# Attention and lookup FFN on one core: six pieces of batch 0's work given other places between its two score stages

## The chip, the cores and the metric

The kernel runs on one core of a Trainium2 chip. The metric is the device time of one execution in microseconds; the kernel before takes 795.89 us (median of three runs, 795.85 to 796.12). One more execution was recorded by the profiler, and the profile below is from it.

## The reference

For each of four batches of 512 rows (512 wide) the layer adds a cross attention over 512 context rows (16 heads of 32) and then an FFN whose three weight matrices are given as indices into a table of 16 numbers. The first 496 context rows and the last 16 have projections, norms and softmaxes of their own, and the two results are added.

```python
def block(x, ctx, p):
    y = layernorm(x)
    q = ln(heads(y @ Wq + bq), qn_w, qn_b)
    k, v = ln(heads(ctx[:, :-16] @ Wk + bk), kn_w, kn_b), heads(ctx[:, :-16] @ Wv + bv)
    kd, vd = split(heads(ctx[:, -16:] @ Wkv_dca + bkv_dca)); kd = ln(kd, kn_dca_w, kn_dca_b)
    a = softmax(q @ k.T * 32**-0.5) @ v + softmax(q @ kd.T * 32**-0.5) @ vd
    x = x + a @ Wo + bo
    y = layernorm(x)
    gate, up = y @ lut[gate_idx].T, y @ lut[up_idx].T          # 1376 wide
    return x + (silu(gate) * up) @ lut[down_idx].T
```

## The kernel before

Five queues run beside each other, each in the order in which its code is written: TensorE (PE), VectorE (DVE), ScalarE (ACT), GpSimd (POOL) and the DMA queue of SyncE (SP). They wait for each other by semaphores alone, so the order of the code is the order of the work. Matrix products are taken as three f16 products of a high half and a low half of each operand; for a weight, ACT makes the high half and DVE the low half.

A batch has two score stages. In the first, 32 steps (slots 10 to 41; `S_ONE` is 10), PE makes the scores of two heads for 128 queries, DVE takes the maxima (L1607), and ACT exponentiates and sums (L1106). Between the stages the logarithms of the sums are needed (slots 42 `S_SUM`, 43 `S_SHIFT` and 44): DVE finishes the 16 extra keys of the last query tile (`dca_top`, `dca_shift` L1397, `dca_sum` L1401), ACT exponentiates them (L1153), loads the logarithm's table and takes it (L1116, L1121), DVE forms the shifts (L1628 to L1635, which counts `c_set`), PE transposes them (L2183), and DVE copies them out (L1638, `aug_set`). In the second stage, 16 steps (slots 45 to 60; `S_TWO` is 45), PE makes transposed scores of four heads with the shift added (L2195, then L2201), ACT exponentiates them into probabilities (L1140), and PE multiplies with the values (L2227). Batches 1 to 3 split the probabilities of three steps in four; batch 0 does not.

During batch 0 the FFN weights are also made from their indices, in 33 chunks, and this is the work that the change touches:

- POOL converts a block's indices (`convert`, L678 and L679: 11 blocks), SP stores them and loads each chunk back four times replicated (`store_idx`, `load_rep`).
- DVE makes the selecting bits of a chunk in two instructions (`one_hot`, L1228), PE looks them up with 32 matmuls (`look_up`, L1899: 16 for the high half, then 16 for the low half).
- ACT copies the high half out (`lookup_out`, L893, counts `l_out`) and DVE the low half (`low_out`, L1237, counts `l_free`).

The PSUM banks of these halves are shared by turns: the high half of chunk 15 goes where the low half of chunk 14 lay and so waits for `low_out(14)`; from chunk 16 on each half has a bank of its own and waits for the same half of the chunk before. In the first stage two banks are also shared with 12 early projections for the next batches (`EARLY`; L1827), which ACT copies out (`early_out`, L933). The last, number 11, goes through v_early[3] to the DRAM tensor v_next (`values_away`, L523 on SP), and the exponential of slot 46 waits until all such stores have landed (`v_out`).

In the second stage a slot's PE order is: transposed scores of the slot, values of the slot before, one `look_up`. In slot 45 it looks up chunk 15, in 46 chunk 16, in 47 chunk 17. DVE's slot 45 is `one_hot(17)`, `low_out(15)`, and the moments of the next batch's first tile (L1289 to L1294); its slot 46 is that tile's standardising (L1299, behind POOL's L707), `one_hot(18)`, `low_out(16)`. A `one_hot(c)` waits until PE has read the bits of chunk c-2.

`Wo` is staged in `st_o`, its four high halves are made on ACT in the first stage, and DVE makes the four low halves (L1674) in slot 44; PE first reads them in batch 1.

Of the kernel before, what the change touches and what calls it, by code (L numbers as in the profile page):

```python
# [25 lines left out]
G = H * HD // P  # L26
HG = P // HD
NU = 2 * T
NQ = T * G
NS = 2 * NQ  # L30
NR = 2 * G * T
IT = -(-INTER // P)
# [33 lines left out]
def block_at(it):  # L66

    return it * BLOCK - (2 * KQ * (P - LAST) if it > SHORT else 0)
# [19 lines left out]
S_SHIFT = S_SUM + 1  # L88
S_TWO = S_SHIFT + 2
# [33 lines left out]
EARLY_FROM = 4  # L123
EARLY = [("v", t) for t in range(T)] + [("k", t) for t in (1, 2, 3, 0)] + [("w", t) for t in range(T)]
# [23 lines left out]
def lookups_in(slot):  # L148

    return range(LOOKUP_FROM[slot], LOOKUP_FROM[slot] + LOOKUPS[slot]) if slot in LOOKUPS else ()  # L150
# [84 lines left out]
def xattn_ffn(nc, A, out):  # L235
    nc.disable_value_cache = True
    ctx = ExitStack()
    with ctx:
# [184 lines left out]
        s = {n: ctx.enter_context(nc.semaphore(n)) for n in names}  # L423
# [208 lines left out]
        def _(pool):  # L632
# [7 lines left out]
            def link(ins):  # L640
                n[0] += 1
                ins.then_inc(s["pool_chain"], 1)
                pool.wait_ge(s["pool_chain"], n[0])
# [27 lines left out]

            def convert(it, chunks=0):
                lo, hi = block_at(it), block_at(it + 1)
                if chunks:
                    pool.wait_ge(s["oh_set"], NJ * chunks)
                pool.wait_ge(s[f"idx_in{it % STAGES}"], 32 * (it // STAGES + 1) + (48 if it % STAGES == SHORT else 0))
                staged = l_idx[it % STAGES][:, 0:hi - lo]
                link(pool.tensor_scalar(staged, staged, F32_BIAS, F32_ONE, ALU.add, ALU.mult))  # L678
                pool.tensor_copy(wf_hi[:, lo:hi].bitcast(U16), staged.bitcast(F32)).then_inc(s["idx_16"], 1)  # L679
# [83 lines left out]
            def core(a, before, between, nxt, prev):  # L763
# [9 lines left out]
                if prev is None:  # L773
                    rstd(0)
                    convert(0)
                    for u in range(1, len(units)):
                        rstd(u)
                    convert(1)
                    low_half(a, 7, 0)
                    convert(2, 1)  # L780
                    context_low(2)
                    low_half(a, 8, 2)
# [98 lines left out]
        def _(act):  # L881
# [8 lines left out]
            def lookup_out(c):  # L890
                lo, hi = CHUNKS[c]
                act.wait_ge(s["l_hi"], c + 1)
                act.activation(wf_hi[:, lo:hi], ps[:, shared_bank("hi", c), 0:hi - lo], ACT.Copy, scale=1.0 / BIT_VALUE).then_inc(s["l_out"], 1)  # L893
# [27 lines left out]
            def context_hi(bt, raw, dst):  # L921
                act.wait_ge(s["ctx_in"], nth(bt, 16, 16))
                act.activation(dst[0].rearrange("p k s -> p (k s)"), raw, ACT.Copy).then_inc(s["cT_hi"], 1)

            def early_out(e):
                kind, t = EARLY[e]
                if kind in "vw":
                    act.wait_ge(s["v_done"], nth_value((0 if kind == "v" else 1, 1), t + 1))
                    if kind == "w":
                        act.wait_ge(s["v_out"], 16 * T)  # L930
                    elif t == 2:
                        act.wait_ge(s["tr_lo"], len(UNITS_0))
                    act.activation(v_early[t], ps[:, shared_bank("early", e), :], ACT.Copy, scale=1.0 / WS).then_inc(s["v_evac"], 1)  # L933
                else:
                    act.wait_ge(s["k_done"], e - T + 1)
                    act.activation(k_early[t], ps[:, shared_bank("early", e), :], ACT.Copy).then_inc(s["k_evac"], 1)
# [225 lines left out]
            def prepare(slot):  # L1162
                if slot in (S_ONE + 4, S_ONE + 6, S_ONE + 8, S_ONE + 10):
                    g = (slot - S_ONE) // 2 - 2
                    act.wait_ge(s["wo_in"], 16)
                    act.activation(wo[0][:, g, :], st_o[:, g * D:(g + 1) * D], ACT.Copy, scale=WS).then_inc(s["wo_hi"], 1)
                if slot == S_ONE + 1:
                    context_hi((0, 1), ctx_early, cT_early)
                if slot == S_ONE + 13:
                    act.wait_ge(s["c2_in"], 16)  # L1170
                    act.activation(cT_second[0].rearrange("p k s -> p (k s)"), ctx_early, ACT.Copy).then_inc(s["c2_hi"], 1)
                if S_ONE <= slot < S_SUM:
                    for c in lookups_in(slot):
                        if 0 <= c - EARLY_FROM < len(EARLY):
                            early_out(c - EARLY_FROM)
                        if c < NQ - 1:
                            lookup_out(c)
                if slot >= S_TWO:
                    for c in lookups_in(slot):
                        lookup_out(c - 2)  # L1180

            core((0, 0), prepare, (0, 1), None)

            def ffn_of(f):
# [21 lines left out]
        def _(dve):  # L1206
# [10 lines left out]
            def one_hot(c, halves=range(NJ)):  # L1217
                lo, hi = CHUNKS[c]
                n_ = NR4 * (hi - lo)
                dve.wait_ge(s[f"rep_in{c % REPS}"], 16 * NR4 * (c // REPS + 1))  # L1220
                if c == 0:
                    dve.wait_ge(s["j_set"], 1)
                elif c == 1:
                    dve.wait_ge(s["ps1"], T)
                for q in halves:
                    if c >= 2:
                        dve.wait_ge(s["oh_used"], NJ * (c - 2) + q + 1)
                    dve.tensor_scalar(l_oh[NJ * (c % 2) + q][:, 0:n_], l_rep[c % REPS][:, 0:n_], l_j[:, q:q + 1], BIT_MASK,  # L1228
                                      (ALU.logical_shift_left, ALU.logical_shift_right)[q], ALU.bitwise_and).then_inc(s["oh_set"], 1)

            def low_out(c):
                lo, hi = CHUNKS[c]
                dve.wait_ge(s["oh_used"], NJ * (c + 1))
                for i, at_ in enumerate(idx_at):
                    if lo < at_ + 2 * STEP and hi > at_:
                        dve.wait_ge(s["idx_16"], max(it + 1 for it in range(IT) if it % STAGES == i))
                dve.tensor_scalar(wf_lo[:, lo:hi], ps[:, shared_bank("lo", c), 0:hi - lo], 1.0 / BIT_VALUE, None, ALU.mult).then_inc(s["l_free"], 1)  # L1237
# [435 lines left out]
            def low(dst, src, hi):  # L1673
                return dve.scalar_tensor_tensor(out=dst, in0=src, scalar=WS, in1=hi, op0=ALU.mult, op1=ALU.subtract)  # L1674
# [96 lines left out]
                dve.tensor_scalar(bvs[:, :], bvs[:, :], PS, None, ALU.mult).then_inc(s["bvs_set"], 1)  # L1771

            def prepare(slot):
                if slot == S_SHIFT + 1:
                    dve.wait_ge(s["wo_hi"], G)
                    for g in range(G):
                        low(wo[1][:, g, :], st_o[:, g * D:(g + 1) * D], wo[0][:, g, :]).then_inc(s["wo_lo"], 1)
                if slot == S_SUM:
                    one_hot(NQ - 1, (1,))
                for c in lookups_in(slot):  # L1780
                    if c < NCH - 1:
                        one_hot(c, (0,) if c == NQ - 1 else range(NJ))
                    if slot < S_SUM - 1 and c:
                        low_out(c - 1)
                    if slot >= S_SHIFT + 1:
                        low_out(c - 2)

            core((0, 0), prepare, (0, 1), None)

            def ffn_of(f):  # L1790
# [544 lines left out]
```

## Time and profile before

| | |
|---|---|
| Median of 3 runs | 795.89 us |
| Profiled execution | 793.83 us |
| Its span (first to last instruction) | 792.0 us |
| PE busy | 743.5 us, 94% |
| DVE busy | 594.5 us, 75% |
| ACT busy | 480.8 us, 61% |
| POOL busy | 311.8 us, 39% |
| PE's mean granted clock | 0.991 of full speed |

The profiled execution's time is its span and 1.83 us around it. Times in the rows are microseconds from the span's start. A row of the timeline has start, duration, engine, line, operation, output and input with their sizes, and how many instructions run together; in square brackets stands the idle time of that engine just ahead of it and what ended it. A record of DVE or POOL begins when the engine takes the instruction up, so time in which it is held up counts as its duration. Buffer numbers are left out: `wf_lo` may be its part that holds staged indices, and `arena` holds most tiles.

### The profile page before, as it was taken

The numbers are of one execution on the slowest core, as the hardware profiler recorded it, in microseconds if no ns is written. First come the engines' busy times: TensorE is split into PE (matmuls) and PEld (weight loads), VectorE is DVE, ScalarE is ACT, GpSimd is POOL, SyncE is SP. The second block draws the span as 40 slices with busy tenths as digits, with TensorE's granted clock in tenths as the row PEclk, the third lists the DMA queues.
The fourth block names the chain that finished last, engine by engine and source line by source line (L and its number), as shares of the span: only waits on it lengthen the run. The fifth ranks groups of instructions, "written<-read, shape, count | busy, mean of one in ns | idle before, by whom it ended". The sixth has DMA issues, their size and how long they took to land.

```text
span 792.0 us, 15297 instructions
## 1 busy us (share of the span) xinstructions
PE 743.5 (94%) x6025; PEld 309.8 (39%) x6025; DVE 594.5 (75%) x1039; ACT 480.8 (61%) x976; POOL 311.8 (39%) x310
## 2 busy tenths in 40 slices
PE   3877796999999999999999999999999999999998
PEld 1332232333443333334543333335433333365445
DVE  8979999677787996896879979858599957563221
ACT  3588888577456986672658866635489856511100
POOL 5996433001755443124855421235635300114320
PEclk9999998899999999999999999999999999999999
DMA  8739998586330000321400002222000000100001
GB/s 257 189 105 280 280 277 236 141 199 139 112 81 9 1 1 28 82 55 60 127 2 2 1 1 72 67 76 54 2 1 2 1 27 29 42 13 1 1 14 40
DMA packets 75911, 61.52 MB, mean 78 GB/s; under 512 B 34944, under 2 KB 62336, under 8 KB 75584
## 3 DMA queue, kind: packets, MB, share of 16 engines
q1 hardware_dynamic: 75056, 60.29, 28.3%
q8 instruction: 47, 0.77, 0.4%
q10 hardware_dynamic: 784, 0.26, 0.2%
q14 instruction: 24, 0.20, 0.1%
HBM read 43.55 MB, written 10.55 MB: 68 GB/s over the span
## 4 chain that ended last, share of the span: by engine, by line
PE 71%; DVE 15%; issue 4%; POOL 4%; ACT 3%; DMA 2%; SPq 0%; DVEq 0%; POOLq 0%
PE ps L1827 46%; PE ps L2195 6%; PE ps L2166 5%; PE ps L1899 4%; PE ps L2221 4%; PE ps L2227 3%; POOL hrstd L771 2%; DVE arena L1228 2%; PE ps L2201 2%; ACT ps L1106 2%; DMA wf_lo<-in_idx 1%; DVE nmax L1607 1%; DVE stat L1289 1%; PE ps L2062 1%; DVE arena L1326 1%
## 5 line engine op out<-in xcount | busy, mean ns | idle before, releaser
L1827 PE MATMUL ps<-arena,wf_hi 128*128 128x512 f16 (+1 forms) x704 | 201.5, 370 | 0.8 <-DVE arena L1249 0.8
L1106 ACT ACTIVATE ps<-ps,nmax 128x496 f32<-128x496 f32 x256 | 166.2, 652 | 23.3 <-DVE nmax L1612 23.3
L1140 ACT ACTIVATE arena<-ps 128x1024 f32<-128x1024 f32 x128 | 124.2, 1022 | 73.9 <-PE ps L2201 73.6
L1827 PE MATMUL ps<-arena,wf_lo 128*128 128x512 f16 (+1 forms) x352 | 130.1, 370 | 0.0
L1649 DVE TENSOR_TENSOR arena<-arena 128x1024 f16<-128x1024 f32 x72 | 94.1, 1362 | 29.8 <-ACT arena L1140 29.2
L1827 PE MATMUL ps<-wf_hi,arena 128*128 128x512 f16 (+3 forms) x374 | 114.9, 368 | 0.6 <-DVE arena L1253 0.6
L771 POOL TENSOR_TENSOR hrstd<-hvar,mhalf 128x16 f32<-128x16 f32 (+1 forms) x33 | 98.2, 2988 | 39.9 <-DVE hvar L1359 39.7
L1827 PEld LDWEIGHTS ps<-arena,wf_hi 128*128 128x128 f16 x704 | 64.6, 98 | 83.9 <-issue 20.5
L707 POOL TENSOR_TENSOR xrstd<-xvar,mhalf 128x1 f32<-128x1 f32 x32 | 31.5, 985 | 140.0 <-DVE xvar L1294 140.0
L1899 PE MATMUL ps<-arena,wf_lo 128*32 128x512 fp8e4 (+1 forms) x1056 | 65.2, 387 | 10.9 <-DVE wf_lo L1237 9.1
L1827 PE MATMUL ps<-wf_lo,arena 128*128 128x512 f16 (+3 forms) x187 | 68.5, 367 | 0.0
L1613 DVE TENSOR_REDUCE nmax<-ps 128x1 f32<-128x496 f32 x96 | 63.8, 665 | 0.0
L1612 DVE TENSOR_REDUCE nmax<-ps 128x1 f32<-128x496 f32 x96 | 63.8, 665 | 0.0
L1228 DVE TENSOR_SCALAR arena<-arena,wf_lo 128x2048 uint16<-128x2048 uint16 (+1 forms) x66 | 53.7, 853 | 11.0 <-PE ps L1899 10.6
L2166 PE MATMUL ps<-arena 32*128 32x512 f16 x768 | 53.5, 382 | 6.8 <-ACT ps L1106 5.2
L638 POOL TENSOR_TENSOR idle<-mhalf 128x1 f32<-128x1 f32 x44 | 9.3, 210 | 126.9 <-DVE arena L1267 117.7
L1827 PEld LDWEIGHTS ps<-wf_hi,arena 128*128 128x128 f16 (+1 forms) x374 | 36.3, 97 | 55.6 <-issue 21.0
L904 ACT ACTIVATE arena<-ps 128x512 f32<-128x512 f32 x40 | 23.8, 595 | 53.6 <-PE ps L1827 53.6
L2195 PE MATMUL ps<-arena 32*128 32x512 f16 x768 | 53.5, 382 | 0.0
L1106 ACT ACTIVATION_READ_ACCUMULATOR ps<-ps,nmax 128x1 f32 x256 | 53.5, 209 | 0.0
L1253 DVE SCALAR_TENSOR_TENSOR arena<-arena,ps 128x512 f32<-128x512 f32 x40 | 27.3, 683 | 34.4 <-ACT arena L904 34.4
L702 POOL TENSOR_TENSOR arena<-arena 128x512 f16<-128x512 f32 (+1 forms) x44 | 50.8, 1154 | 3.7
(171 smaller groups left out, 1142.3 us busy)
## 6 DMA issues: line engine op xcount, KB each, us to landing
arena<-bits SPq DMA_DIRECT2D x124, 128.0 KB, 3.7
arena<-in_x SPq DMA_DIRECT2D x32, 256.0 KB, 3.0
wf_lo<-in_idx SPq DMA_DIRECT2D x10, 512.0 KB, 5.3
bits<-wf_hi SPq DMA_DIRECT2D x10, 384.0 KB, 6.2
out<-arena SPq DMA_DIRECT2D x15, 256.0 KB, 2.1
wf_lo<-in_idx SPq DMA_DIRECT2D x11, 256.0 KB, 8.8
arena<-in_ctxT SPq DMA_DIRECT2D x5, 512.0 KB, 3.8
v_next<-arena SPq DMA_DIRECT2D x8, 256.0 KB, 6.7
```

Source lines behind the costliest of these rows:

```text
L702: pool.tensor_tensor(hT[1][0:m, k, :], sg[it % 2][0:m, :], hT[0][0:m, k, :], ALU.subtract).then_inc(s["h_lo"], 1)
L771: pool.tensor_tensor(hrstd[0:n_, u % 2, :], hvar[0:n_, u % 2, :], mhalf[0:n_, :], ALU.pow).then_inc(s["hrstd_set"], 1)
L1106: last = act.activation(sc, sc, ACT.Exp, bias=nmax[:, 0, t, h:h + 1], accum_out=den[:, 0, t, h:h + 1])
L1140: act.activation(probs[n_ % 2][:, 2 * p:2 * p + 2, :], ps[:, bank:bank + 2, :], ACT.Exp).then_inc(s["probs_set"], 1)
L1228: dve.tensor_scalar(l_oh[NJ * (c % 2) + q][:, 0:n_], l_rep[c % REPS][:, 0:n_], l_j[:, q:q + 1], BIT_MASK, (ALU.logical_shift_left, ALU.log ...
L1612: dve.tensor_reduce(nmax[:, 0, t, 2 * p:2 * p + 1], sc[:, 0:1, DCA:S], AX_X, ALU.max, negate=True).then_inc(s["max_set"], 1)
L1613: dve.tensor_reduce(nmax[:, 0, t, 2 * p + 1:2 * p + 2], sc[:, 1:2, DCA:S], AX_X, ALU.max, negate=True)\
L1649: dve.tensor_tensor(p_lo[n_ % 2][:, pair, :], probs[n_ % 2][:, pair, :], p_hi[n_ % 2][:, pair, :], ALU.subtract).then_inc(s["probs_lo"], 1)
L1827: last = pe.matmul(dst, l, r, start=(first and i == 0), stop=(stop and i == len(todo) - 1))
L1899: last = pe.matmul(ps[g * 32:(g + 1) * 32, bank, 0:w], l_c[a_][:, NJ * e + q, :], bits[:, e, g * w:(g + 1) * w], start=(q == 0 and e == 0) ...
L2166: last = pe.matmul(ps[:, pair_bank(m + j // 2) + j % 2, :], qT[x_][of_head(j), g, cols], kT[y_][of_head(j), g, :], start=(k == 0), stop=(k ...
L2195: pe.matmul(ps[:, SC + j, :], kT[x_][of_head(j), g, cols], qT[y_][of_head(j), g, :], start=(k == 0), stop=False)
```

## The change

Six things of batch 0 get other places; no instruction is added or left out, and PE's and SP's orders stay as they are.

1. DVE's `low_out(14)` moves from the end of slot 44 to slot 42, ahead of `dca_sum`.
2. DVE's second half of `one_hot(15)` (the "pass") moves from slot 42 to slot 43, behind `dca_sum`.
3. ACT's `early_out(11)` moves from slot 41 to slot 44, behind the logarithm.
4. POOL's last `convert(10)` waits for `c_set`, which it did not.
5. Of `Wo`'s four low halves DVE makes two in slot 45, ahead of `one_hot(17)`, and two in slot 46, behind the standardising and ahead of `one_hot(18)`.
6. So DVE's `one_hot(16)` follows `aug_set`'s copy directly in slot 44.

```diff
             def convert(it, chunks=0):
                 lo, hi = block_at(it), block_at(it + 1)
+                if it == IT - 1:
+                    pool.wait_ge(s["c_set"], 1)
                 if chunks:
...
                 if S_ONE <= slot < S_SUM:
                     for c in lookups_in(slot):
-                        if 0 <= c - EARLY_FROM < len(EARLY):
+                        if 0 <= c - EARLY_FROM < len(EARLY) - 1:
                             early_out(c - EARLY_FROM)
                         if c < NQ - 1:
                             lookup_out(c)
+                if slot == S_SHIFT + 1:
+                    early_out(len(EARLY) - 1)
...
             def prepare(slot):
-                if slot == S_SHIFT + 1:
+                if slot in (S_TWO, S_TWO + 1):
                     dve.wait_ge(s["wo_hi"], G)
-                    for g in range(G):
+                    for g in range(slot - S_TWO, G, 2):
                         low(wo[1][:, g, :], st_o[:, g * D:(g + 1) * D], wo[0][:, g, :]).then_inc(s["wo_lo"], 1)
                 if slot == S_SUM:
+                    low_out(NQ - 2)
+                if slot == S_SHIFT:
                     one_hot(NQ - 1, (1,))
                 for c in lookups_in(slot):
                     if c < NCH - 1:
                         one_hot(c, (0,) if c == NQ - 1 else range(NJ))
                     if slot < S_SUM - 1 and c:
                         low_out(c - 1)
-                    if slot >= S_SHIFT + 1:
+                    if slot >= S_TWO:
                         low_out(c - 2)
```

DVE's order from the second half of `one_hot(15)` to the end of slot 44, before (the `wf_lo<-ps` row is `low_out(14)`, the two rows `arena<-arena,wf_lo` ahead of it are `one_hot(16)`):

```order
L1228 TENSOR_SCALAR arena<-arena,wf_lo 128x2048 [waits oh_used,rep_in0]
L1401 TENSOR_REDUCE den<-arena 128x16 [waits ed_set]
L1628 TENSOR_TENSOR shift<-nmax,den 128x128 [waits ln_set]
L1630 TENSOR_TENSOR caug<-nmax,den 128x16x4 x2
L1635 TENSOR_TENSOR caug<-shift,caug 128x16x4 [waits c_hi,shift_set]
L1635 TENSOR_TENSOR caug<-shift,caug 128x16x4
L1638 COPY arena<-ps 128x512 [waits aug_ps]
L1674 SCALAR_TENSOR_TENSOR wo<-arena,wo 128x512 [waits wo_hi]
L1674 SCALAR_TENSOR_TENSOR wo<-arena,wo 128x512 x3
L1228 TENSOR_SCALAR arena<-arena,wf_lo 128x2048 [waits oh_used,rep_in1]
L1228 TENSOR_SCALAR arena<-arena,wf_lo 128x2048 [waits oh_used]
L1237 TENSOR_SCALAR wf_lo<-ps 128x512 [waits oh_used]
```

and the same stretch now, with the lines of the changed file:

```order
L1241 TENSOR_SCALAR wf_lo<-ps 128x512 [waits oh_used]
L1405 TENSOR_REDUCE den<-arena 128x16 [waits ed_set]
L1232 TENSOR_SCALAR arena<-arena,wf_lo 128x2048 [waits oh_used,rep_in0]
L1632 TENSOR_TENSOR shift<-nmax,den 128x128 [waits ln_set]
L1634 TENSOR_TENSOR caug<-nmax,den 128x16x4 x2
L1639 TENSOR_TENSOR caug<-shift,caug 128x16x4 [waits c_hi,shift_set]
L1639 TENSOR_TENSOR caug<-shift,caug 128x16x4
L1642 COPY arena<-ps 128x512 [waits aug_ps]
L1232 TENSOR_SCALAR arena<-arena,wf_lo 128x2048 [waits oh_used,rep_in1]
L1232 TENSOR_SCALAR arena<-arena,wf_lo 128x2048 [waits oh_used]
L1678 SCALAR_TENSOR_TENSOR wo<-arena,wo 128x512 [waits wo_hi]
L1678 SCALAR_TENSOR_TENSOR wo<-arena,wo 128x512
```

`low_out(14)` went from the end of the stretch to its start, the pass of chunk 15 went behind the sum, and the last two rows are already slot 45.

DVE's slot 46, from slot 45's `low_out(15)` on, before:

```order
L1237 TENSOR_SCALAR wf_lo<-ps 128x512 [waits oh_used]
L1289 BN_STATS stat<-arena 128x6 [waits x_in0]
L1210 MEMSET idle 128x1 [waits stat1]
L1292 BN_AGGR mv<-stat 128x2
L1294 TENSOR_SCALAR xvar<-mv 128x1 [waits mean1]
L1299 TENSOR_SCALAR arena<-arena,mv,xrstd 128x512 [waits rstd1]
L1228 TENSOR_SCALAR arena<-arena,wf_lo 128x2048 [waits oh_used,rep_in0]
L1228 TENSOR_SCALAR arena<-arena,wf_lo 128x2048 [waits oh_used]
L1237 TENSOR_SCALAR wf_lo<-ps 128x512 [waits oh_used]
```

and now:

```order
L1241 TENSOR_SCALAR wf_lo<-ps 128x512 [waits oh_used]
L1293 BN_STATS stat<-arena 128x6 [waits x_in0]
L1214 MEMSET idle 128x1 [waits stat1]
L1296 BN_AGGR mv<-stat 128x2
L1298 TENSOR_SCALAR xvar<-mv 128x1 [waits mean1]
L1303 TENSOR_SCALAR arena<-arena,mv,xrstd 128x512 [waits rstd1]
L1678 SCALAR_TENSOR_TENSOR wo<-arena,wo 128x512 [waits wo_hi]
L1678 SCALAR_TENSOR_TENSOR wo<-arena,wo 128x512
L1232 TENSOR_SCALAR arena<-arena,wf_lo 128x2048 [waits oh_used,rep_in0]
L1232 TENSOR_SCALAR arena<-arena,wf_lo 128x2048 [waits oh_used]
L1241 TENSOR_SCALAR wf_lo<-ps 128x512 [waits oh_used]
```

Two halves of `Wo` now stand ahead of `one_hot(18)` and of `low_out(16)`, the last row.

ACT's order at the end of the first stage, before (L933 is `early_out(11)`):

```order
L1106 ACTIVATE ps,den<-ps,nmax 128x496 [waits max_set] x2
L933 ACTIVATE arena<-ps 128x512 [waits v_out,v_done]
L1153 ACTIVATE arena<-arena 128x256 [waits sd_set]
L1116 ACT_TABLE_LOAD
L1116 ACTIVATE warm<-arena 128x1 [waits S_exp]
L1121 ACTIVATE den<-den 128x128 [waits bvs_set,den_set]
L1140 ACT_TABLE_LOAD
```

and now:

```order
L1108 ACTIVATE ps,den<-ps,nmax 128x496 [waits max_set] x2
L1155 ACTIVATE arena<-arena 128x256 [waits sd_set]
L1118 ACT_TABLE_LOAD
L1118 ACTIVATE warm<-arena 128x1 [waits S_exp]
L1123 ACTIVATE den<-den 128x128 [waits bvs_set,den_set]
L935 ACTIVATE arena<-ps 128x512 [waits v_out,v_done]
L1142 ACT_TABLE_LOAD
```

`early_out(11)` stands behind the logarithm and ahead of the load of the exponential's table.

## Rows read from the trace of the kernel before

**Rows 1.** Windows: busy us (x count) of PE, PEld, DVE, ACT, POOL; PE clock, DMA share, GB/s.

```profile
129.20:134.60 5.40, 0.03 (x1) 0.02 (x1) 4.75 (x9) 5.08 (x10) 2.71 (x2) 0.82 0.60 207
...
134.60:137.10 2.50, 2.41 (x20) 0.78 (x20) 1.86 (x4) 0.04 (x1) 0.00 (x0) 0.50 0.76 215
...
143.30:199.00 55.70, 55.49 (x844) 21.15 (x844) 40.98 (x74) 41.50 (x54) 6.25 (x6) 1.00 0.66 162
```

**Rows 2.** The chain that ended last, from 134 us: start, us, what.

```profile
135.58 2.49 DVE wo L1674 x4
138.06 1.33 DVE arena L1228 x2
139.39 0.61 DVE wf_lo L1237
...
140.05 3.29 PE ps L1899 x31
```

**Rows 3.** Timeline, end of the first stage to the logarithm.

```profile
128.77 1.60 POOL L678 TENSOR_SCALAR wf_lo<-wf_lo 128x1536 int32<-128x1536 int32 x1 [4.72 <-DMA wf_lo<-in_idx]
...
129.59 1.06 DVE L1397 TENSOR_TENSOR arena<-arena,nmax 128x256 f32<-128x256 f32 x1
...
130.26 0.64 ACT L933 ACTIVATE arena<-ps 128x512 f32<-128x512 f32 x1
130.44 1.53 POOL L679 CAST wf_hi<-wf_lo 128x1536 uint16<-128x1536 f32 x1
130.57 1.95 DVE L1228 TENSOR_SCALAR arena<-arena,wf_lo 128x2048 uint16<-128x2048 uint16 x1
130.74 0.46 ACT L1153 ACTIVATE arena<-arena 128x256 f32<-128x256 f32 x1
131.22 1.28 ACT L1116 ACT_TABLE_LOAD   x1
...
132.88 0.31 ACT L1121 ACTIVATE den<-den 128x128 f32<-128x128 f32 x1 [0.16 <-DVE den L1401]
```

**Rows 4.** Two lines of DVE, whole run: duration ns min/median/max, first and last start.

```profile
L1397 DVE TENSOR_TENSOR arena<-arena,nmax x4: 424/426/1061, 129.6 to 629.6; 128x256 f32<-128x256 f32 x4
...
L1237 DVE TENSOR_SCALAR wf_lo<-ps x33: 546/682/692, 63.4 to 213.7; 128x512 f16<-128x512 f32 x31, 128x384 f16<-128x384 f32 x2
```

**Rows 5.** Timeline, from the shifts to the first exponential of the second stage.

```profile
134.38 0.43 SPq L523 DMA_DIRECT2D v_next<-arena  x1
...
134.61 0.58 PE L2183 MATMUL ps<-ident_h,caug 128*128 128x128 f16 x4 [5.38 <-DVE caug L1635]
...
135.13 1.47 PE L2195 MATMUL ps<-arena 32*128 32x512 f16 x12
135.24 0.42 DVE L1638 COPY arena<-ps 128x512 f16<-128x512 f16 x1 [0.77 <-PE ps L2183]
...
136.39 0.64 PE L2201 MATMUL ps<-arena 32*128 32x512 f16 x4
137.06 1.94 ACT L1140 ACTIVATE arena<-ps 128x1024 f32<-128x1024 f32 x2 [2.57 <-PE ps L2201]
```

**Rows 6.** Timeline, slots 45 to 47.

```profile
142.92 1.42 DVE L1228 TENSOR_SCALAR arena<-arena,wf_lo 128x2048 uint16<-128x2048 uint16 x2 [2.93 <-PE ps L1899]
143.27 0.83 PE L2195 MATMUL ps<-arena 32*128 32x512 f16 x12
...
144.35 1.94 ACT L1140 ACTIVATE arena<-ps 128x1024 f32<-128x1024 f32 x2 [1.76 <-PE ps L2201]
...
147.08 1.41 DVE L1228 TENSOR_SCALAR arena<-arena,wf_lo 128x2048 uint16<-128x2048 uint16 x2
148.41 0.69 DVE L1237 TENSOR_SCALAR wf_lo<-ps 128x512 f16<-128x512 f32 x1
148.83 1.91 PE L1899 MATMUL ps<-arena,wf_lo 128*32 128x512 fp8e4 x32
```

**Rows 7.** The stores to v_next, eight of them.

```profile
DMA to landing us min/median/max: 3.0/6.7/7.4
```

## The prediction

> **What bounds the kernel now.** I read the windows of batch 0 first. From 143.3 to 199.0 us PE is busy 55.49 of 55.70 us at full clock, and DVE and ACT have room (40.98 and 41.50): the second stage is PE's, and what PE starts earlier it ends earlier. Ahead of it stands a hole: from 129.2 to 134.6 PE does 0.03 us of work, and the granted clock of the next stretch reads 0.50, the 1.2 GHz level [rows 1]. The chain of waits says what fills it: DVE's four low halves of Wo (2.49 us), one_hot(16) (1.33) and low_out(14) (0.61), and only then, at 140.05, PE's look_up(15) in 3.29 us [rows 2]. PE had ended the shift part of its scores at 136.39 + 0.64 = 137.03 [rows 5], so it stood 3.02 us for low_out(14), whose data had been there since slot 41. The timelines give the two places that matter: the path to the logarithm [rows 3] and slots 45 to 47 [rows 6].
>
> All times below are on the trace's axis. The profiled execution took 793.83 us, 2.06 less than the median of the runs shown; a gain worked out in it is taken off the median.
>
> **Path to the logarithm.** Before, ACT put early_out(11) (from 130.26, 0.64) between the last exponential of the stage and that of the extra keys, which so began at 130.74; POOL's first instruction of convert(10) held DVE's shift L1397 up, 1.06 us against 0.43 in the other batches [rows 3, 4]; and POOL's second made the pass of chunk 15 last 1.95 us (130.57 to 132.52), behind which the sum of the extra keys waited: the logarithm began at 132.88, with 0.16 us of waiting for that sum [rows 3]. Now:
> - L1397 ends at 129.59 + 0.43 = 130.02, low_out(14) takes 0.69 (the like row of chunk 16 [rows 6]) to 130.71. The extra keys' exponential begins at about 130.28 and ends 0.46 later, at 130.74. So low_out(14) is hidden by it; without that cover it would cost at most 0.69 on a sum that has slack.
> - The sum, some 0.4 us, ends at 131.2. The table load begins at 130.76 instead of 131.22, and without the 0.16 the logarithm can begin at 132.88 - 0.16 - 0.46 = 132.26: 0.62 earlier. ACT sets it, not the sum.
> - The pass, 0.74 without POOL, runs from 131.2 to 131.9 beside the table load. SP's next load waits for it and so starts no later than before.
> - early_out(11) runs behind the logarithm to 133.2; the exponential's table (1.28, as the logarithm's [rows 3]) is in by 134.5, and the first exponential comes at 136.4. Cover: 1.9 us.
>
> So shifts, transposes and scores move by 0.6: transposes 134.0, copy L1638 134.64 to 135.06, last shift matmuls end at 136.4, first exponentials 136.45 to 138.4 [rows 5]. PE's own twelve L2195, at half clock 1.47 us, stay the later of the two things that L2201 waits for.
>
> **look_up(15).** With low_out(14) long done, PE goes on at 136.4 instead of 140.05. I keep the half clock, since the hole of 129.2 to 134.0 is nearly as long: 3.29 us, to 139.7. Slot 46's scores, at 143.27 before [rows 6], could then start at 139.7: 3.6 us. At full clock (1.91 us, as look_up(17) [rows 6]) it would be 138.4.
>
> **What is late next: DVE.** convert(10) now starts at c_set, about 133.9, and lies beside one_hot(16). The rows show strict turns: the pass taken up at 130.57 ended 0.55 us after POOL's instruction ended (130.44 + 1.53 = 131.97, then 132.52) [rows 3]. By turns here: POOL's L678 to 135.45; first half of one_hot(16) to 136.0; POOL's L679 to 137.5; second half to 138.0; then slot 45's two Wo halves (2.49 / 2 = 1.25 [rows 2]) to 139.25. one_hot(17) also needs look_up(15), which released it 0.42 us ahead of its end (142.92 against 140.05 + 3.29 = 143.34): 139.3. So D, its start, is about 139.25 instead of 142.92, from both sides.
>
> From D on, DVE's slots 45 and 46 run as before plus the two Wo halves: 147.08 - 142.92 = 4.16 to where one_hot(18) stood, 1.25 for the halves, 1.33 to low_out(16), 0.69 for it, 0.04 to PE: D + 7.47 [rows 2, 6]. That is 146.72. PE's low half of look_up(17) needs it; the half began at 148.83 + 1.91 / 2 = 149.8 before, and without DVE it could begin at 146.2. So PE stands half a microsecond there, and the gain that is left is 149.8 - (D + 7.47) = 142.3 - D = **3.05 us**. From there one_hot(19) waits for PE again, as the 2.93 us of idle ahead of one_hot(17) did [rows 6], and DVE has some 14 us of room in the stage [rows 1]: one stall, not one per slot. The same 3.05 goes through to the end.
>
> Bounds. If turns with POOL cost nothing and the clock comes back, D is 138.1 at best: gain 4.2; with PE at full clock all the way 4.6. If the copy L1638, which never lay beside POOL in the trace, must wait for both POOL instructions (133.9 + 1.60 + 1.53 = 137.0), it ends at 137.3, look_up(15) runs from 138.2 to 141.5, D is 141.1 and the gain 1.2. I take no hold for the copy: the nearest row is low_out, which reads PSUM too, and none of its 33 instances took over 0.692 us, though most lie in the stretch of POOL's converts [rows 4]; both ends stay in the range. Below nothing DVE can't fall by this, since no instruction is added.
>
> The Trainium skill (SBUF — State Buffer, "Who interferes with whom") says that DVE and GpSimd share one pair of ports under an exclusive lock, held for a whole instruction by whichever starts first, for DVE instructions in a two-port mode or with two SBUF inputs. The rows of L1397 and the pass agree, with 1.06 for 0.43 and 0.55 us behind POOL's end. The rule speaks against moving convert(10) next to one_hot(16), and the turns above are that price. It would leave the copy, one PSUM input, free, and it would hold up the Wo halves, two SBUF inputs, only until POOL's end at 137.5, which is over by then: the sum is the same by it.
>
> **Rivals.**
> A. The forecast: D near 139.25, gain 2.4 to 3.8, 792.8. Chance 0.56.
> B. POOL's port decides: POOL takes both its instructions in a row ahead of the copy or of one_hot(16). For it: the 1.95 us pass. Against it: turns everywhere else. The copy's case above gives 1.2, one_hot(16) alone behind both about 2.4; near 1.5, 794.4. Chance 0.18.
> C. The clock comes back, or never drops, and POOL's turns are short: 4.2, 791.7. For it: the hole shrinks by 0.6 us and PE works on from 134.0 without the 3 us pause. Against it: DVE's D, which a faster PE does not move. Chance 0.15.
> D. The change does not do what it says: another condition of look_up(15) (early_out(11) frees the bank of its low half, or chunk 15's bits) comes as late as low_out(14) did. Both are over by 133.2 in the sum, so only the 0.6 ahead and nothing of the 3 would be left: 795.3. Chance 0.05.
> E. The other side: the last store to v_next. It follows early_out(11), whose copy now ends at 133.2 instead of 130.9; SP has the load of chunk 18 ahead of it, so the issue comes at about 133.8 (134.38 before [rows 5]). ACT's exponential of slot 46 waits for its landing. It is wanted at about 140.8; the eight stores took 3.0 to 7.4 us [rows 7], so it lands at 136.8 to 141.2. It costs from 7.0 us on, and the kernel gets slower only from a landing past 144.35, where that exponential began before [rows 6], a store of 10.5 us. At 12.5 us: 146.3, 2 us slower, 797.9. Chance 0.06, with it the mishaps that I don't see.
>
> **Numbers.** What can be told from no change is 0.2%, 1.6 us. Faster by more: A, C and a part of B, 0.80. Within: the rest of B, D, part of E, 0.14. Slower: 0.06. The predicted time is 795.89 - 3.05 = 792.8. The range 791.2 to 794.8 takes in gains of 1.1 to 4.7: A, C and most of B.
>
> **What would show it.** The logarithm 0.6 us earlier against the end of the stage's exponentials; PE's L1899 directly behind L2201 with no idle; POOL's two L680/L681 beside one_hot(16), whose two halves then last about 1 and 2 us; one_hot(17) some 3.7 us earlier; a PE idle of about 0.5 us behind low_out(16) in look_up(17), and none like it later. It is wrong if PE waits ahead of look_up(15) again, if ACT's exponential of slot 46 waits for a store, if the stall on DVE returns in each slot, or if the gain at 199 us is not that at the end.

## The result and the profile after

| | before | changed |
|---|---|---|
| Median, first set of runs | 795.94 us (6 runs) | 791.75 us (6 runs) |
| Ratio, 95% interval | | 0.9942 (0.9921 to 0.9963) |
| Median, second set | 796.00 us (10 runs) | 791.35 us (6 runs) |
| Ratio, 95% interval | | 0.9941 (0.9927 to 0.9955) |
| Profiled execution, span | 793.83, 792.0 us | 791.07, 789.2 us |

The changed kernel is 4.2 and 4.65 us faster by the medians; the intervals of the two ratios stand for 2.9 to 6.3 and 3.6 to 5.8 us. 792.8 was forecast, a gain of 3.05.

The timeline of the changed kernel, columns as in [rows 3]; L1108 is the last exponential of the first stage, L1401 the shift of the extra keys, L1241 `low_out`, L1232 `one_hot`, L1905 `look_up`, L2201 a slot's scores:

```profile
130.10 0.42 DVE L1401 TENSOR_TENSOR arena<-arena,nmax 128x256 f32<-128x256 f32 x1
130.12 0.68 ACT L1108 ACTIVATE ps<-ps,nmax 128x496 f32<-128x496 f32 x1
130.44 0.68 DVE L1241 TENSOR_SCALAR wf_lo<-ps 128x512 f16<-128x512 f32 x1
...
130.77 0.46 ACT L1155 ACTIVATE arena<-arena 128x256 f32<-128x256 f32 x1
131.25 1.28 ACT L1118 ACT_TABLE_LOAD   x1
...
131.60 0.74 DVE L1232 TENSOR_SCALAR arena<-arena,wf_lo 128x2048 uint16<-128x2048 uint16 x1
...
132.65 0.29 ACT L1123 ACTIVATE den<-den 128x128 f32<-128x128 f32 x1
...
134.21 0.43 SPq L523 DMA_DIRECT2D v_next<-arena  x1
134.31 1.47 POOL L680 TENSOR_SCALAR wf_lo<-wf_lo 128x1536 int32<-128x1536 int32 x1 [9.75 <-DVE caug L1639]
...
134.99 0.42 DVE L1642 COPY arena<-ps 128x512 f16<-128x512 f16 x1 [0.77 <-PE ps L2189]
...
135.34 2.86 DVE L1232 TENSOR_SCALAR arena<-arena,wf_lo 128x2048 uint16<-128x2048 uint16 x2
...
135.85 1.80 POOL L681 CAST wf_hi<-wf_lo 128x1536 uint16<-128x1536 f32 x1
136.14 0.64 PE L2207 MATMUL ps<-arena 32*128 32x512 f16 x4
...
136.71 3.41 PE L1905 MATMUL ps<-arena,wf_lo 128*32 128x512 fp8e4 x32
...
138.12 1.28 DVE L1678 SCALAR_TENSOR_TENSOR wo<-arena,wo 128x512 f16<-128x512 f32 x2
...
139.59 1.42 DVE L1232 TENSOR_SCALAR arena<-arena,wf_lo 128x2048 uint16<-128x2048 uint16 x2 [0.19 <-PE ps L1905]
...
140.06 0.83 PE L2201 MATMUL ps<-arena 32*128 32x512 f16 x12
...
141.13 1.94 ACT L1142 ACTIVATE arena<-ps 128x1024 f32<-128x1024 f32 x2 [1.88 <-PE ps L2207]
...
147.02 1.05 PE L1905 MATMUL ps<-arena,wf_lo 128*32 128x512 fp8e4 x16 [0.36 <-DVE wf_lo L1241]
...
148.00 0.83 PE L2201 MATMUL ps<-arena 32*128 32x512 f16 x12
...
192.76 0.83 PE L2201 MATMUL ps<-arena 32*128 32x512 f16 x12
```

The reader is to see four things. The pass (131.60) lasts 0.74 us where it lasted 1.95, and nothing waits for it [rows 3]. PE goes from L2207 straight into look_up(15) at 136.71, with no idle in brackets; before it stood 3.02 us there. DVE's `one_hot(16)` and POOL's L680 and L681 take turns, 2.86 us for two instructions that take 1.42 at 139.59. And PE's new wait is the 0.36 us at 147.02, the low half of look_up(17), for `low_out(16)`.

Executions differ in the stretches ahead of all this, so I measure from the end of the first stage's last exponential. In the kernel before it starts here, and slot 60's scores there:

```profile
129.61 0.68 ACT L1106 ACTIVATE ps<-ps,nmax 128x496 f32<-128x496 f32 x1
...
195.43 0.83 PE L2195 MATMUL ps<-arena 32*128 32x512 f16 x12
```

Slot 60 is 195.43 - 130.29 = 65.1 us behind it before, and 192.76 - 130.80 = 62.0 now: 3.2 us. The span shows 2.8, because the changed kernel's last exponential fell 0.5 us later in its profile; from slot 60 to the end it is 596.6 and 596.4 us.

The windows of the changed kernel, columns as in [rows 1], still show the half clock, but for a shorter time:

```profile
129.20:134.00 4.80, 0.55 (x3) 0.05 (x1) 3.81 (x11) 4.75 (x13) 0.00 (x0) 0.89 0.63 215
134.00:136.50 2.50, 2.13 (x20) 0.80 (x20) 1.73 (x5) 0.73 (x1) 2.12 (x2) 0.50 0.92 259
136.50:140.00 3.50, 3.50 (x36) 1.07 (x32) 3.31 (x4) 2.44 (x3) 1.15 (x1) 0.53 0.21 55
140.00:143.30 3.30, 3.30 (x56) 1.39 (x56) 2.55 (x8) 2.17 (x3) 0.56 (x1) 1.00 0.88 270
```

The same last window in the kernel before:

```profile
140.00:143.30 3.30, 3.25 (x36) 1.15 (x40) 0.38 (x1) 0.60 (x1) 0.00 (x0) 0.56 0.84 235
```

### The profile page after: what moved, and what is told of

It reads as the page before. It is cut to its first block, busy times and chain, and to the rows that moved or that the text cites. A ratio compares the mean times of both kernels' runs of the same rounds, so it can differ in the third digit from the quotient of the medians.

```text
span 789.2 us, 15297 instructions
## 1 busy us (share of the span) xinstructions
PE 743.7 (94%) x6025; PEld 309.9 (39%) x6025; DVE 594.9 (75%) x1039; ACT 480.6 (61%) x976; POOL 310.9 (39%) x310
## 4 chain that ended last, share of the span: by engine, by line
PE 71%; DVE 15%; issue 4%; POOL 4%; ACT 4%; DMA 2%; SPq 0%; DVEq 0%; POOLq 0%
PE ps L1833 46%; PE ps L2201 6%; PE ps L2172 5%; PE ps L1905 4%; PE ps L2227 4%; PE ps L2233 3%; POOL hrstd L773 2%; DVE arena L1232 2%; ACT ps L1108 2%; PE ps L2207 2%; DVE stat L1293 1%; DVE nmax L1611 1%; DMA wf_lo<-in_idx 1%; PE ps L2068 1%; DVE arena L1330 1%
## 5 line engine op out<-in xcount | busy, mean ns | idle before, releaser
L1108 ACT ACTIVATE ps<-ps,nmax 128x496 f32<-128x496 f32 x256 | 166.2, 652 | 23.3 <-DVE nmax L1616 23.3
L1905 PE MATMUL ps<-arena,wf_lo 128*32 128x512 fp8e4 (+1 forms) x1056 | 65.5, 387 | 8.4 <-DVE wf_lo L1241 6.7
L1232 DVE TENSOR_SCALAR arena<-arena,wf_lo 128x2048 uint16<-128x2048 uint16 (+1 forms) x66 | 54.5, 865 | 7.3 <-PE ps L1905 7.3
L1108 ACT ACTIVATION_READ_ACCUMULATOR ps<-ps,nmax 128x1 f32 x256 | 53.5, 209 | 0.0
L2201 PE MATMUL ps<-arena 32*128 32x512 f16 x768 | 53.5, 381 | 0.0
```

Of the source, the lines that this page charges most:

```text
L1108: last = act.activation(sc, sc, ACT.Exp, bias=nmax[:, 0, t, h:h + 1], accum_out=den[:, 0, t, h:h + 1])
L1905: last = pe.matmul(ps[g * 32:(g + 1) * 32, bank, 0:w], l_c[a_][:, NJ * e + q, :], bits[:, e, g * w:(g + 1) * w], start=(q == 0 and e == 0) ...
L2201: pe.matmul(ps[:, SC + j, :], kT[x_][of_head(j), g, cols], qT[y_][of_head(j), g, :], start=(k == 0), stop=False)
```

## The experiments

All positions in us from the end of the last exponential of the first stage, worked out of one trace of each kernel as above (from unrounded times, so the rows shown can give 0.01 more); ratio to the kernel before, with its interval, from runs on the same chip. The median of the kernel before lay between 795.26 and 796.22 us in these sets of runs, so medians of different rows can differ by a microsecond for that alone.

| kernel | one_hot(17) | slot 46 | slot 48 | slot 60 | median | ratio |
|---|---|---|---|---|---|---|
| before | 12.63 | 12.98 | 20.38 | 65.13 | | |
| before_b | 13.30 | 13.96 | 21.79 | 66.54 | 795.02 | 0.9985 (0.9967 to 1.0002) |
| before_c | 12.32 | 12.98 | 21.03 | 65.78 | | |
| changed | 8.78 | 9.25 | 17.19 | 61.95 | 791.75 | 0.9942 (0.9921 to 0.9963) |
| after_again | 8.51 | 8.33 | 16.91 | 61.67 | 791.35 | 0.9941 (0.9927 to 0.9955) |
| e1_low | 9.59 | 10.00 | 17.39 | 62.15 | 792.10 | 0.9953 (0.9935 to 0.9972) |
| e2_path | 13.43 | 14.05 | 21.45 | 66.20 | 796.08 | 1.0011 (0.9992 to 1.0030) |
| e3_wo_back | 9.83 | 8.91 | 17.02 | 61.78 | 791.34 | 0.9956 (0.9933 to 0.9980) |
| e4_pool_free | 9.16 | 9.82 | 17.69 | 62.45 | 791.97 | 0.9957 (0.9938 to 0.9975) |
| e5_warm | 8.51 | 6.95 | 16.91 | 61.68 | 791.21 | 0.9950 (0.9931 to 0.9969) |
| e6_wo_late | 8.68 | 8.91 | 16.31 | 61.06 | 791.20 | 0.9947 (0.9926 to 0.9967) |
| e7_all | 6.75 | 6.96 | 14.35 | 59.71 | 788.70 | 0.9918 (0.9898 to 0.9938) |
| e8_before_warm | 12.74 | 13.40 | 21.82 | 66.57 | 795.13 | 0.9997 (0.9980 to 1.0014) |
| e9_no_warm | 8.78 | 9.09 | 16.48 | 61.85 | 792.94 | 0.9956 (0.9941 to 0.9972) |

**e1_low: low_out(14) alone, in the kernel before.**

```diff
                 if slot == S_SUM:
+                    low_out(NQ - 2)
                     one_hot(NQ - 1, (1,))
...
-                    if slot >= S_SHIFT + 1:
+                    if slot >= S_TWO:
                         low_out(c - 2)
```

> The kernel before with low_out(14) alone moved to slot 42, ahead of the pass and of the extra keys' sum; Wo, early_out(11) and convert(10) as before. Measured from the end of the stage's last exponential, slot 46's scores start at 12.98 us before and 9.26 after, slot 48's at 20.38 and 17.20. Theory (PE stood only for low_out(14)): look_up(15) follows L2201 directly; the logarithm is some 0.7 us later, since low_out stands ahead of the sum; slot 46 at 10.7, slot 48 at 18.1, about 2.2 us off the time before. Rival (another condition holds look_up(15)): slot 46 stays at 13 or later, time unchanged or slower by 0.7.

Slot 60 came at 62.15: this one move brings 3.0 of the trace's 3.2 us, and 3.7 of 4.0 against the mean of before's three profiles (65.8, at the end of this section). In time, 0.9953, it is not told from the whole change. I had expected 0.7 us of it back through a later logarithm; the timeline of e1_low shows why that cost nothing:

```profile
132.89 1.53 POOL L679 CAST wf_hi<-wf_lo 128x1536 uint16<-128x1536 f32 x1
133.02 0.68 DVE L1237 TENSOR_SCALAR wf_lo<-ps 128x512 f16<-128x512 f32 x1
...
133.62 1.34 DVE L1228 TENSOR_SCALAR arena<-arena,wf_lo 128x2048 uint16<-128x2048 uint16 x1
...
139.41 3.35 PE L1900 MATMUL ps<-arena,wf_lo 128*32 128x512 fp8e4 x32
```

low_out lies wholly beside POOL's instruction and takes its 0.68 us; the pass behind it was held by POOL until 134.42 in any case and ends 0.54 later.

**e2_path: the three moves towards the logarithm alone** (the changed kernel with `low_out(14)` and the four Wo halves in slot 44 again).

> The parts that clear the path to the logarithm alone (pass behind the sum, early_out(11) behind the logarithm, convert(10) behind c_set); low_out(14) and Wo's four low halves stay in slot 44 as before. Theory (POOL and DVE take strict turns): the shifts come 0.75 us earlier, but POOL now holds DVE up by about 1.5 us between the copy and low_out(14), so PE waits longer: slot 46 at 13.7 to 14.2 instead of 12.98, the kernel 0.7 to 1.2 us slower than before. Rival (the path parts bring their 0.75 by themselves): slot 46 at 12.2, 0.75 us faster than before.

In the trace the theory held: the shifts came 0.76 us earlier (2.17 for 2.93), slot 46 1.07 us later (0.74 against the mean of before's three profiles, 13.31). The timeline of e2_path:

```profile
135.03 1.47 POOL L680 TENSOR_SCALAR wf_lo<-wf_lo 128x1536 int32<-128x1536 int32 x1 [9.08 <-DVE caug L1639]
...
135.96 4.16 DVE L1678 SCALAR_TENSOR_TENSOR wo<-arena,wo 128x512 f16<-128x512 f32 x4
...
136.57 1.80 POOL L681 CAST wf_hi<-wf_lo 128x1536 uint16<-128x1536 f32 x1
...
142.09 3.56 PE L1903 MATMUL ps<-arena,wf_lo 128*32 128x512 fp8e4 x32 [4.69 <-DVE wf_lo L1241]
```

The Wo halves take 4.16 us where they took 2.49 [rows 2], the difference being POOL's L680, which ended at 136.50, and L681 between them, and PE's wait grows from 3.02 to 4.69. In time this is not told from before (1.0011), so the loss of 0.7 to 1.2 us that was expected is not shown there.

**e3_wo_back: Wo's halves in slot 44 as before.**

```diff
-                if slot in (S_TWO, S_TWO + 1):
+                if slot == S_SHIFT + 1:
                     dve.wait_ge(s["wo_hi"], G)
-                    for g in range(slot - S_TWO, G, 2):
+                    for g in range(G):
```

> The changed kernel with Wo's four low halves back in slot 44. Theory (DVE has room while PE looks up chunk 15, and what the halves cost in slot 46 they cost in slot 44 too): one_hot(17) starts about 1.1 us later, 9.9 instead of 8.8 from the last exponential, there is no Wo ahead of one_hot(18), and slot 48 starts at 17.1 to 17.3 as in the changed kernel (17.20): no difference in time. Rival (the move of Wo is what opened the way): slot 48 at 18.5 to 19.7, 1.3 to 2.5 us slower than the changed kernel.

one_hot(17) started at 9.83 and slot 60 at 61.78: no loss, in the trace or in time. The move of Wo brings nothing by itself.

**e4_pool_free: convert(10) without its wait** (the two added lines in `convert` taken out).

> The changed kernel without POOL's wait for c_set, so that convert(10) lies beside the extra keys again. Theory (the wait takes POOL off the shift and off the pass): the shift L1401 takes 1.06 us again, the logarithm comes 0.4 us later (2.25 from the last exponential instead of 1.85), one_hot(16) takes 1.4 instead of 2.86 us but one_hot(17) waits for PE anyway; slot 48 at 17.6, 0.4 us slower than the changed kernel. Rival (holding one_hot(16) up costs more than it saves): slot 48 at 17.0 or earlier.

Slot 60 at 62.45, 0.5 us later than in the changed kernel, of which 0.4 at the logarithm (2.23 for 1.85), as the theory said; in time the two can't be told apart.

**e5_warm: PE kept at work in the hole.**

```diff
                 between(S_SHIFT)
+                if prev is None:
+                    pe.wait_ge(s["S_exp"], NS - 2)
+                    for _ in range(19):
+                        pe.matmul(ps[:, TB, :], wq[0][:, 0, 0:P], wq[0][:, 1, :], start=True, stop=True)
                 pe.wait_ge(s["S_exp"], nth(a, NS, NS))
```

> The changed kernel with 19 extra 128x512 matmuls into an unused bank on PE between its last early projection and the transposes of the shifts, so that PE does not stand idle there. In the changed kernel, from the last exponential: look_up(15) 5.9, slot 46 at 9.25, slot 48 at 17.19, slot 60 at 61.95, and the clock at half level from 2.2 to 9.0. Theory (DVE sets slot 48 whatever PE's clock is): full clock throughout, look_up(15) about 5.1 and 1.9 us long, slot 46 at 7.4, but one_hot(17) only 0.1 earlier (POOL's hold and two Wo halves), so slot 48 at 17.0 and slot 60 at 61.8: 0.1 to 0.2 us. Rival (the half clock sets the stage): slot 48 at 15.3, slot 60 at 60.0, 1.9 us faster than the changed kernel.

The theory held: slots 48 and 60 came within 0.12 us of it, and only slot 46 was 0.45 earlier than expected. Timeline of e5_warm:

```profile
131.16 4.26 PE L2189 MATMUL ps<-wq 128*128 128x512 f16 x19
...
136.93 1.91 PE L1905 MATMUL ps<-arena,wf_lo 128*32 128x512 fp8e4 x32
...
142.64 1.05 PE L1905 MATMUL ps<-arena,wf_lo 128*32 128x512 fp8e4 x16 [0.72 <-DVE wf_lo L1241]
...
148.01 1.05 PE L1905 MATMUL ps<-arena,wf_lo 128*32 128x512 fp8e4 x16 [1.49 <-DVE wf_lo L1241]
```

look_up(15) takes 1.91 us instead of 3.41, slot 46 starts 2.3 us earlier, and PE gives it back in two waits for DVE: slot 60 is 0.27 us earlier than in the changed kernel's first profile, and where it is in its second (61.67).

**e6_wo_late: the two halves of slot 46 in slots 47 and 48.**

```diff
-                if slot in (S_TWO, S_TWO + 1):
+                if slot - S_TWO in ({0: (0, 2), 2: (1,), 3: (3,)}):
                     dve.wait_ge(s["wo_hi"], G)
-                    for g in range(slot - S_TWO, G, 2):
+                    for g in ({0: (0, 2), 2: (1,), 3: (3,)})[slot - S_TWO]:
```

> The changed kernel with the two Wo halves of slot 46 moved on, one to slot 47 and one to slot 48, where DVE waits for PE. Theory (PE's stall in look_up(17) is from these halves): low_out(16) ends 1.25 us earlier, no wait of PE for it, slot 48 at 16.65 instead of 17.19, slot 60 at 61.4: 0.4 to 0.55 us faster. Rival (each slot has no room on DVE): the stall moves on to look_up(18) or look_up(19), slot 60 at 61.9.

From slot 46 to slot 48 it is 7.40 us instead of 7.94: the stall of look_up(17) is gone and did not move on. The rest of the 0.89 us is slot 46's own start, 0.34 earlier in this execution. Against the changed kernel's second profile slot 60 is 0.61 earlier. In time, 0.9947, it is not told from the changed kernel.

**e7_all and e9_no_warm: the extra matmuls, convert(10) in two parts, Wo spread one by one; and the same without the extra matmuls.** Beside e5_warm's lines:

```diff
                 if it == IT - 1:
-                    pool.wait_ge(s["c_set"], 1)
+                    pool.wait_ge(s["sd_set"], T)
...
                 link(pool.tensor_scalar(staged, staged, F32_BIAS, F32_ONE, ALU.add, ALU.mult))
+                if it == IT - 1:
+                    pool.wait_ge(s["c_set"], 1)
...
+                    if prev is None and n_ == 0:
+                        low(wo[1][:, 2, :], st_o[:, 2 * D:3 * D], wo[0][:, 2, :]).then_inc(s["wo_lo"], 1)
...
-                if slot in (S_TWO, S_TWO + 1):
+                if slot - S_TWO in ({0: (0,), 3: (1,), 4: (3,)}):
```

> Three things together on the changed kernel: the extra matmuls that keep PE at full clock; convert(10) begun behind the shift of the extra keys and only its second instruction behind c_set; Wo's halves one by one in slot 45, behind slot 45's moments, and in slots 48 and 49. Theory (DVE and the clock are each the next bound when the other is taken away): one_hot(16) done at 6.3 from the last exponential, one_hot(17) at 7.0, slot 46 at 7.0 to 7.5, slot 48 at 14.4 to 14.9, slot 60 at 59.2 to 59.7: 2.3 to 2.8 us faster than the changed kernel. Rival (the last store's landing holds ACT's exponential of slot 46): slot 46 as said, slot 47 late by what the landing exceeds 8.2, slot 48 up to 17.

> e7_all without the extra matmuls: convert(10) in two parts and Wo's halves spread, clock left alone. Theory (DVE's relief and the clock are worth more together than one by one): one_hot(16) done at 6.3 from the last exponential, but one_hot(17) only at 8.7 behind look_up(15) at half clock; slot 46 at 8.9 to 9.3, slot 48 at 16.3 to 16.7, slot 60 at 61.0 to 61.4, as e6_wo_late (61.06). Rival (DVE's relief alone makes e7_all's gain): slot 60 at 59.7 to 60.2.

e7_all's slot 60 came at 59.71, 2.2 us ahead of the changed kernel (2.0 ahead of its second profile), and its median is the lowest of all, 788.70 us; the interval of its ratio still overlaps that of the changed kernel. Its timeline:

```profile
137.78 1.90 DVE L1234 TENSOR_SCALAR arena<-arena,wf_lo 128x2048 uint16<-128x2048 uint16 x2
...
137.99 0.38 PE L2215 MATMUL ps<-arena 32*128 32x512 f16 x4
...
138.31 1.91 PE L1909 MATMUL ps<-arena,wf_lo 128*32 128x512 fp8e4 x32
...
140.41 0.83 PE L2209 MATMUL ps<-arena 32*128 32x512 f16 x12 [0.19 <-ACT arena L1144]
```

Now the exponentials set slot 46, and the store to v_next does not. Without the matmuls one_hot(17) waits for PE at 8.78 and slot 48 comes at 16.48 as expected. Up to slot 48 the full clock alone (e5_warm) gave 0.3 us, DVE's relief alone (e9_no_warm) 0.7, both together 2.8, against the changed kernel's first profile; against its second it is 0.0, 0.4 and 2.6. In time neither of the two alone can be told from the changed kernel. Slot 60 of e9_no_warm missed the expectation by 0.45; the waits of e9_no_warm name one more stall:

```profile
PE ps L1909 <- DVE wf_lo L1243: 0.8, 1, 0.8
```

It is in look_up(20), behind the Wo half of slot 49, where the next tile is standardised too; e7_all has the same half and the same wait of 0.8 us there, so at slot 60 the figures are 0.3, 0.1 and 2.2, and the 0.1 is the relief less this stall. With the places of e6_wo_late (slots 47 and 48) it should go; that was not run.

**e8_before_warm: the extra matmuls in the kernel before** (22 of them).

> The kernel before with 22 such extra matmuls at the same place. Theory: PE still stands for low_out(14) until 9.7 from the last exponential, but look_up(15) then takes 1.9 instead of 3.3 us: slot 46 at 11.6 instead of 12.98, slot 60 at 63.7 instead of 65.1, 1.4 us faster than before. Rival (the three idle microseconds in front of look_up(15) bring the half clock all the same, or one_hot(17) sets the pace): slot 46 at 12.9.

The theory fell and the rival held. The timeline of e8_before_warm:

```profile
135.99 0.83 PE L2199 MATMUL ps<-arena 32*128 32x512 f16 x12
...
140.91 3.60 PE L1899 MATMUL ps<-arena,wf_lo 128*32 128x512 fp8e4 x32 [3.87 <-DVE wf_lo L1237]
```

PE came to its wait for low_out(14) at full clock (its scores took 0.83 us, where [rows 5] have 1.47), stood 3.87 us, and look_up(15) took 3.60 us all the same. With the hole ahead filled, the wait alone was followed by the half clock, so filling the hole is worth nothing as long as the wait is there.

**after_again, before_b, before_c: the same kernels once more.** Time shows 4.2 to 4.65 us, the first traces 3.2.

> The changed kernel once more, for its time and for how much of its trace repeats. Theory (what the change gives lies between the last exponential and slot 48, and what else differs between executions is from stretches ahead of it): slot 60 at 61.6 to 62.0 from the last exponential, 65.1 before, and a gain in time of 3.2 us, ratio 0.996. Rival (the change also moves something that the profiled execution does not show): slot 60 as said, gain 4.2 us or more, ratio 0.9947.

> The kernel before once more, profiled again. The timed gain of the changed kernel is 4.2 and 4.7 us in two sets of runs, the trace's 3.2 to 3.5 (slot 60 at 65.13 from the last exponential before, 61.95 and 61.67 after). Theory (the first profile of before fell in a good position of the half clock): slot 60 at 65.5 to 66.5 here, with the half clock reaching further into slots 46 and 47. Rival (before's stretch repeats and the rest of the timed gain is scatter from the stretches ahead of it): slot 60 at 65.0 to 65.3.

> The same as before_b, one more profile: slot 60 from the last exponential at 65.5 to 66.5 by the theory, at 65.0 to 65.3 by the rival.

The theory of before_b held: slot 60 before is at 65.13, 66.54 and 65.78, a mean of 65.8, and at 61.95 and 61.67 in the changed kernel, 61.8. That is 4.0 us, and agrees with both sets of runs. The 66.54 lies at the edge of what was expected. Slot 46's scores and the window around them in before_c:

```profile
146.26 1.47 PE L2195 MATMUL ps<-arena 32*128 32x512 f16 x12
```

```profile
143.30:146.00 2.70, 2.70 (x32) 0.79 (x20) 0.40 (x1) 0.60 (x1) 0.00 (x0) 0.50 1.00 281
```

Where [rows 6] show 0.83 us, these scores took 1.47, for the clock was still at its 1.2 GHz level. In before_b the shift L1397 besides took 1.73 us beside POOL's L678, which began with it (1.06 [rows 3], 0.42 in before_c):

```profile
130.83 1.47 POOL L678 TENSOR_SCALAR wf_lo<-wf_lo 128x1536 int32<-128x1536 int32 x1 [4.87 <-DMA wf_lo<-in_idx]
130.84 1.73 DVE L1397 TENSOR_TENSOR arena<-arena,nmax 128x256 f32<-128x256 f32 x1
```

## Why the prediction was right

The mechanism was right, step by step, measured from the last exponential (130.29 before):

- **Path to the logarithm.** 0.62 us forecast, 0.74 measured. low_out(14) lay beside the extra keys' exponential, the sum was not late.
- **look_up(15)** directly behind L2207: forecast at 6.1, came at 5.91; slot 46 forecast at 9.4, came at 9.25.
- **Strict turns with POOL.** one_hot(16) was forecast to end at 7.7 and ended at 7.4. The copy L1642 took 0.42 us beside POOL's L680: it was not held, so rival B's dearer case is out. The Trainium skill's rule (SBUF — State Buffer, "Who interferes with whom"), by which DVE contends with GpSimd in a two-port mode or with two SBUF inputs, agrees with the rows on both sides: the copy with its one PSUM input went free, and the Wo halves with two SBUF inputs were held in e2_path (4.16 for 2.49).
- **DVE next.** one_hot(17) forecast at 8.96, came at 8.78; PE's stall in look_up(17) half a microsecond, 0.36 measured, once (1.00 in after_again). In after_again look_up(15) took 2.82 us instead of 3.41 and slot 46 started 0.92 us earlier, but slot 48 only 0.28. e5_warm is the test of the claim that a faster PE would not help, and e7_all of its other half.
- **The store to v_next** landed 3.0 us after its issue (134.21 in the timeline), long ahead of slot 46's exponential at 141.13. Rival E did not decide in any run.

The measured 791.75 falls on the figure of rival C (791.7), but not by C's mechanism: in the profiled execution the granted clock stayed at 0.50 and 0.53 from 134.0 to 140.0, and one_hot(16) took 2.86 us. That the two agree is chance.

The size was off: 3.05 us forecast, 4.2 and 4.65 measured, while the first pair of traces shows 3.2. The term that was mis-sized is the one taken off: 149.8 and 142.92 for the kernel before, read from one profile and carried to a median 2.06 us above it as if the difference lay elsewhere. It lay partly in this stretch: before's slot 60 is 0.65 and 1.4 us later in the other two profiles. In before_b the logarithm came 0.67 us later (3.26 for 2.59) behind the shift that POOL held, and the longer half clock up to slot 48 cost the other 0.7; in before_c the logarithm came earlier (2.33), and the half clock cost 0.9. Neither profile of the changed kernel has that hold (L1401 takes 0.42 us in both) or half clock in slot 46 (0.83 us for its scores in both). The three profiled executions of the kernel before average 2.1 us above the first: 0.7 of it lies in this stretch, which the change shortens, and 1.4 ahead of it, where the change moves nothing. So the gain against a mean execution is 4.0, not 3.05.

The prediction also gave the parts no shares. low_out(14) alone is 3.0 of 3.2 us in the trace (e1_low). The other moves are worth about 0.2 together, POOL's wait 0.5 within them (e4_pool_free), Wo's nothing (e3_wo_back), and the path to the logarithm without low_out gains nothing (e2_path). These small shares are differences of one profile each, and two profiles of the changed kernel differ by 0.3 themselves; in time none of them is told apart. What is shown is the large one, low_out(14).

## What to carry to other kernels

When an engine stands behind a queue of small jobs, look for the one job that it waits for and whether its data has long been there: moving that one ahead brought nearly all, and the rest of the rearrangement almost nothing. What is next must be looked up on both sides at once: up to slot 48 full clock on PE and room on DVE were worth 0.3 and 0.7 us apart, 2.8 together. And a gain read in one profile is a gain against that one execution: read the stretch in two or three before you size it.

## What the runs showed of the hardware that was not expected

The same instructions met the half clock at different places. Windows of the first stage, of the kernel before and of e7_all, which do the same work there:

```profile
55.00:65.00 10.00, 6.32 (x92) 2.67 (x92) 9.82 (x12) 8.89 (x25) 8.33 (x7) 0.83 0.68 183
...
88.00:95.00 7.00, 5.92 (x80) 2.09 (x70) 5.96 (x8) 6.48 (x20) 1.55 (x2) 1.00 1.11 282
```

```profile
55.00:65.00 10.00, 6.79 (x84) 2.80 (x88) 9.40 (x11) 8.58 (x25) 8.33 (x7) 0.66 0.64 173
...
88.00:95.00 7.00, 5.86 (x54) 1.74 (x58) 4.55 (x7) 6.01 (x17) 0.77 (x1) 0.76 1.04 269
```

PE is busy about as long in both, yet the granted clock is 0.83 and 1.00 in the one and 0.66 and 0.76 in the other, and the first stage ended at 130.3 and 133.5 us. Over all 14 profiles that end lies between 129.2 and 133.5, a spread of the size of that between executions of one kernel (789.53 to 794.62 for e1_low). That the clock makes it is not shown: e3_wo_back has 0.66 in the first window too (1.00 in the second), and its stage ended earliest, at 129.2. What decides it was not tried.

POOL's wait for its indices differed in the same way: DVE's shift took 1.06, 1.73 and 0.42 us in three executions of one kernel (before, before_b, before_c), where convert(10) began 1.5, 0.7 and 5.7 us ahead of the end of the last exponential. POOL's row names the load of its indices each time, after 4.2 to 4.9 us of idling.
